# Record scatters over 128 partitions instead of 125, and the type slots computed behind the last embedding chunk

## The diff under test

The scatters of the first order cover all 128 partitions. The three idle partitions get slots from an iota on GpSimd: partition 125 + i, column k points at row 416 * 128 + i + 3k of `rec_dst`, in the 25 * 128 rows behind the blocks that are read. Two clears of the slot tables go from VectorE. The work on the node types is cut in two: the one-hot part runs at chunk 36 instead of 38, and the slots are computed after chunk 39.

```diff
             pool.iota(jrow, [[1, NB]], base=0, channel_multiplier=0, allow_small_or_imprecise_dtypes=True)
+            pool.iota(slot_e[0][:, :], [[P - EP, EC]], base=NB * P - EP, channel_multiplier=1)
             pool.drain()
...
                 ln1_vector(ve, c)
-                if c == NCK - 2:
+                if c == NCK - 4:
                     types_vector(ve)
+            type_slots_vector(ve)
             ve.drain()
...
                     pool.indirect_dma_start(
-                        rec_tab[0], bass.IndirectOffsetOnAxis(ap=slot_e[0][0:EP, c * CC + k:c * CC + k + 1].bitcast(U32), axis=0),
-                        RD[s][0][0:EP, k, :], None,
+                        rec_tab[0], bass.IndirectOffsetOnAxis(ap=slot_e[0][:, c * CC + k:c * CC + k + 1].bitcast(U32), axis=0),
+                        RD[s][0][:, k, :], None,
                     ).then_inc(sem(f"rd_sent{s}"), 16)
...
             ve.tensor_tensor(OHt, OHt, valid[:, :].unsqueeze(2).to_broadcast([P, NT, T1]), ALU.mult).then_inc(sem("placed_oh"), 1)
+
+        def type_slots_vector(ve):
+            t_row = iotaz[:, 0:T1]
             place_vector(ve, "t", OHt, T1, TOTt, INCt, EXCt)
...
-            ve.memset(slot_e[0][:, :], 1 << 20)
-            ve.memset(slot_e[1][:, :], 1 << 20)
             ve.wait_ge(sem("ids"), 32)
```

## What the kernel has to compute

```python
x = x + gnn0(layernorm(x), src, dst, edge_weight)          # segment_sum(weight * x[src], dst), then two linears
x = x + moe(layernorm(x))
x = x + gnn1(layernorm(x), node_type, edge_index, edge_attr)
x = x + ffn(layernorm(x))

def gnn1(x, node_type, edge_index, edge_attr):
    row, col = edge_index
    K, Q, V = (typed_linear(x, W, b, node_type) for W, b in ...)   # 19 node types
    e0, e1, e2 = (cos(log(edge_attr[:, i] + 1)[:, None] * w_time + b_time) for i in range(3))
    ...                                                            # softmax over col, and over row, then segment sums
```

## Where the time went without the edit

| what | value |
|---|---|
| time, median of 3 runs | 4085.5 us (4084.53 to 4089.46) |
| the profiled execution | 4087.57 us, span of its records 4085.8 us |
| busy over the span | GpSimd 2878.1 us (70%), TensorE 2617.9 (64%), VectorE 2409.5 (59%), ScalarE 1721.1 (42%) |
| busy in 200 to 300 us | GpSimd 79.58 us, VectorE 32.48, ScalarE 25.17, TensorE 0.00 |
| scatters of the first order, all 400 | 484.7 us busy, 166.3 us of idle time just ahead of them, first at 58.1 us, last at 663.2 us |
| scatters of the second order, all 400 | 487.4 us busy (353.0 + 134.4), from 1210 us on |

### Profiler output for the unedited kernel

One profiled execution on the slowest core, in us unless ns is written; L12 is line 12 of the kernel. 1 busy time (PEld: TensorE's weight loads), 2 busy tenths in 40 slices (PEclk: granted clock), 3 DMA queues, 4 the chain that ended last, 5 costly groups with the idle time before them and its releaser, 6 DMA issues.

```text
span 4085.8 us, 51421 instructions
## 1 busy us (share of the span) xinstructions
PE 2617.9 (64%) x13633; PEld 1807.7 (44%) x13735; DVE 2409.5 (59%) x5005; ACT 1721.1 (42%) x4345; POOL 2878.1 (70%) x2661
## 2 busy tenths in 40 slices
PE   5200002555556598077888877997777778996697
PEld 1000001433346365033455556886444447884456
DVE  7533444555544011533999995556999995665453
ACT  2222220000002111213666665776666667884451
POOL 4777777777768788767777775998777754555640
PEclk5555555677777799588999998998999999997799
DMA  5444445833344565377999996777999885664300
GB/s 168 135 131 130 134 148 102 267 105 105 105 98 139 179 202 170 99 238 223 289 276 274 274 248 154 205 199 196 276 276 272 270 239 139 174 171 124 92 1 32
DMA packets 805880, 720.83 MB, mean 176 GB/s; under 512 B 424290, under 2 KB 700364, under 8 KB 805469
## 3 DMA queue, kind: packets, MB, share of 16 engines
q1 hardware_dynamic: 645116, 399.08, 34.4%
q0 software_dynamic: 153536, 315.11, 27.2%
q10 hardware_dynamic: 6944, 3.34, 0.3%
HBM read 482.09 MB, written 241.99 MB: 177 GB/s over the span
## 4 chain that ended last, share of the span: by engine, by line
DVE 21%; POOL 19%; PE 13%; issue 12%; DVEq 6%; ACT 5%; DMA 5%; ACTq 1%; POOLq 0%; SPq 0%
DVE META L1423 11%; POOL rec_src L564 11%; PE ps L668 5%; DVE AR L1443 5%; DVEq L1439 4%; POOL AR L1661 4%; ACT AR L1717 3%; ACT AR L1719 2%; DVE BIGR L648 1%; DMA AR<-kv_tab,META 1%; PE ps L2433 1%; ACTq L1718 1%; PE ps L1471 1%; DMA v_dst<-AR 1%; DMA AR<-typ_x 1%
## 5 line engine op out<-in xcount | busy, mean ns | idle before, releaser
L1392 POOL DMA_INDIRECT AR<-kv_tab,META x832 | 791.6, 951 | 268.4 <-issue 247.7
L536 POOL DMA_INDIRECT rec_dst<-AR,slot_e x400 | 484.7, 1212 | 166.3 <-issue 166.0
L1423 DVE TENSOR_REDUCE META<-ps 128x8 f32<-128x1024 f32 x416 | 507.5, 1221 | 17.2 <-PE ps L1523 1.1
L1661 POOL TENSOR_TENSOR AR<-AR 128x896 f32<-128x896 f32 x208 | 352.1, 1693 | 234.5 <-ACT AR L1726 231.6
L668 PE MATMUL ps<-AR 128*128 128x256 f32 x832 | 301.6, 527 | 297.5 <-issue 212.4
L622 POOL DMA_INDIRECT AR<-xn_tab,META x416 | 397.1, 955 | 131.4 <-issue 118.6
L1626 DVE TENSOR_TENSOR BIGR<-BIGR,ps 128x260 f32 x832 | 353.8, 425 | 227.2 <-PE ps L1700 142.5
L1700 PE MATMUL ps<-AR 128*128 128x260 f32 x1664 | 418.0, 394 | 11.5 <-POOL AR L1661 5.4
L564 POOL DMA_INDIRECT rec_src<-AR,slot_e x290 | 353.0, 1217 | 92.0 <-issue 87.7
L668 PEld LDWEIGHTS ps<-AR 128*128 128x128 f32 x832 | 209.1, 263 | 390.8 <-issue 344.5
L1521 PE MATMUL ps<-AR,identb 128*128 128x512 bf16 x832 | 349.7, 420 | 10.9 <-issue 5.4
(11 more groups left out here) (432 smaller groups left out, 5788.8 us busy)
## 6 DMA issues: line engine op xcount, KB each, us to landing
v_dst<-AR SPq DMA_DIRECT2D x104, 384.0 KB, 4.2
AR<-v_dst SPq DMA_DIRECT2D x104, 384.0 KB
v_src<-AR SPq DMA_DIRECT2D x104, 384.0 KB, 5.1
AR<-v_src SPq DMA_DIRECT2D x104, 384.0 KB
AR<-in_W_qvk SPq DMA_DIRECT2D x44, 608.0 KB
rec_raw<-AR SPq DMA_DIRECT2D x40, 640.0 KB, 3.3
AR<-rec_dst SPq DMA_DIRECT2D x104, 192.0 KB
AR<-rec_src SPq DMA_DIRECT2D x104, 192.0 KB
```

The source lines that it names most:

```text
L536: pool.indirect_dma_start(rec_tab[0], bass.IndirectOffsetOnAxis(ap=slot_e[0][0:EP, c * CC + k:c * CC + k + 1].bitcast(U32), axis=0), RD[s] ...
L1392: pool.indirect_dma_start(KVR[s][:, u, 0:KV], None, kv_tab, bass.IndirectOffsetOnAxis(ap=META[o][:, g * U + u, 0:1].bitcast(U32), axis=0)) ...
L1423: ve.tensor_reduce(BMALL[o][:, g * U + 2 * half:g * U + 2 * half + 2, :].rearrange("p b h -> p (b h)"), PSA[:, 2048 + 1024 * half:3072 + 1 ...
L1661: pool.tensor_tensor(v, v, VB[s][:, :, D:SROW].unsqueeze(3).to_broadcast([P, U, H1, DK]), ALU.mult).then_inc(sem("pv"), 1)
```

## A guess before measuring

GpSimd's 400 back-to-back record scatters were taken to bound the kernel where the change acts; their saving of 83 to 94 us, taken as 89, from 4085.5 us gave about 3997 us, range 3984 to 4012 us.

## Timing with the edit

Change in run time: -2.4%.

| | before | after |
|---|---|---|
| median of 8 runs each | 4088.84 us (4084.53 to 4090.14) | 3989.77 us (3985.19 to 3995.43) |
| span of the profiled execution | 4085.8 us | 3986.8 us |
| GpSimd busy over the span | 2878.1 us | 2779.2 us |
| scatters of the first order, 400 in all | 484.7 us | 393.9 us |

The kernel is faster: the ratio of after to before is 0.976, with a 95% interval of 0.975 to 0.9771, or about 99 us (94 to 102 by the interval). The forecast was 3997 us with a range of 3984 to 4012 us.

The account below looks back on a forecast made before the run.

Parts of the forecast that it names:

- GpSimd sets the stage's pace, and every scatter's saving counts: First order's record scatters, 58 to 664 us: GpSimd sends 400 back to back, one every 1.49 us; saving 83 to 94 us.
- The price taken from other lines: Record scatter, 1.187 us, priced from a moe_in scatter (0.979 us) and xn_tab gather (0.953 us): each saves 0.21 to 0.23 us.
- The partition count as the cause: Record scatters: 125 partitions instead of 128 taken as why they last longer, though direction and row width differ among compared lines.
- Added rows cost little on the queue: GpSimd's DMA queue: three added rows per scatter, 512 B each, are little against what the queue moves.
- Everything behind starts earlier by what the stage saves: Stages after the record scatters: all start earlier by the stage's saving, 89 us off 4085.5 us.
- The type slots stay hidden: VectorE at the stage's end: moved type work stays hidden; idle wait for metadata shrinks from 32 to about 25 us.
- VectorE's and ScalarE's round stays under 12.6 us: Each chunk of the scatter stage: their own round, about 9 us without the wait, stays below ten scatters' new 12.6 us.
- The strongest way to the other side: Record scatters: something other than 125 partitions causes the 1.19 us; pace stays, time near 4086 us; chance within 0.2% 0.03.

## Looking back

### Why the prediction was right, and which term was too small

The forecast was 3997 us and the kernel took 3989.77 us, a gain of 99 us where 89 had been summed. Of the 10 us between them, 2.6 are the scatters' own saving. The other 7 to 8 lie behind the stage and are uncertain by some 3 us: the median of the kernel before was 4088.84 us in these eight runs, 4085.5 in the three that the forecast started from and 4085.82 in fifteen later ones.

- **GpSimd sets the stage's pace, and every scatter's saving counts.** Right. Before the change 400 record scatters of 125 partitions went back to back, one every 1.49 us; after it they go every 1.26 us, and the last one starts 90.9 us earlier. This is the main cause: a scatter costs GpSimd 0.958 us instead of 1.187 us, and 400 x 0.229 us = 91.6 us. With the scatters changed and the type work left where it was, the kernel took the same 3989.76 us.
- **The price taken from other lines.** The saving was put at 0.21 to 0.23 us, from a scatter and a gather of 128 partitions elsewhere in the kernel (0.979 and 0.953 us). It measured 0.229, at the upper end, next to the gather.
- **The partition count as the cause.** Right, but said too loosely: it isn't that 125 is less than 128. In scatters appended behind the changed kernel's work, 126 and 120 partitions took 0.98 and 0.99 us, 125 took 1.18, 124 took 1.31 and 127 took 2.54 us. The count's largest divisor up to 16 sorts them (14 and 15, 5, 4, 1). The packets show the split: 125 rows went in five shares of 25, 127 in one. With 127 partitions in place of 128 the changed kernel took 4873.47 us, nearly a fifth longer than the kernel before. The Trainium skill, page "DMA: Bandwidth & Descriptors", section "Why a DMA increments its semaphore by 16 and not by 1", states that a transfer is spread over the largest number of DMA engines up to 16 that divides the slowest dimension of both sides, and that 127 partitions get one; it names some direct copies issued from GpSimd as an exception. The durations and packets of the indirect scatters here agree with that rule; that it is the spread over engines that costs GpSimd its time was not shown by itself, since the small packets that come with it (16, 60 and 256 a scatter for 128, 125 and 127) rank the same.
  The changed kernel holds a control of its own: its scatters of the second order still cover 125 partitions, and they kept nearly their time, 1.181 us at the median against 1.187 before.

```profile
L566 POOL DMA_INDIRECT rec_src<-AR,slot_e x290: 1172/1181/2534, 1116.3 to 1726.0; - x145
```

- **Added rows cost little on the queue.** The three rows of 512 B that each scatter gains were held to be little. Right, and too cautious: the queue sent 48 packets fewer per scatter in spite of them, and a scatter lands in 2.3 us instead of 3.2.
- **Everything behind starts earlier by what the stage saves.** This is the term that was mis-sized: the stages behind were given nothing of their own. They gave 4 to 8 us, by which of the two larger sets of runs of the kernel before is taken. Before and after, the first gather of the first layer is 91.7 us apart, the first scatter of the node-type projections 96.0 us, the end 99.0 us. Part of it repeats: the first layer's 416 gathers took 394.5 us of GpSimd together instead of 397.1, and from the first to the last of them 520.0 us instead of 522.6. With the type work put back the gathers gave the same 394.5 us, and with 127 partitions 394.2, so this gain doesn't come from covering 128 partitions; with the type work moved alone they stayed at 397.4. Why unchanged gathers cost less is open. The rest is spread: from the first scatter of the projections to the first gather of the attention the profiled executions took 159.3 us before, 155.0 after and 162.9 with the type work put back. That last execution, the slowest of its five, ended only 90.0 us earlier than the one before, though the kernel's median is that of the changed kernel.
- **The type slots stay hidden.** Right for the stage: VectorE idles 16.25 us for the metadata, down from 32.41. The forecast of about 25 us left out that the slots now stand behind the last chunk's clamp; with the type work put back the idle time was 25.01. In the kernel before, with scatters of 125, moving the type work alone did give 2 to 9 us, which the forecast didn't have and no trace explains; with scatters of 128 it gave nothing that can be told.
- **VectorE's and ScalarE's round stays under 12.6 us.** Their own work on a chunk was put at about 9 us, below ten of the faster scatters. Right: in the chunks read, at 402 to 415 us, VectorE still waits 5.7 us for a scatter to land.
- **The strongest way to the other side**, that the 1.19 us belong to the record scatters and not to 125 partitions, is refuted by scatters of 128 and 125 partitions into another table: 0.96 and 1.18 us.

### What to carry to other kernels

Where indirect DMAs of GpSimd pace a stage, price each by its line and compare lines of different partition counts: counts of 64, 96, 112 and 128 cost 0.91 to 0.96 us here, and 127 cost 2.54. Padding a count with idle partitions that write to unused rows can pay, but the count to pad to is one that divides well, not the nearest. In this kernel the 400 scatters of the second order still cover 125 partitions, and their line holds 11% of the span in the chain of work that ended last, as much as any line; the same padding was not tried there. Before such a change, look whether another engine's round is close behind the new pace; here VectorE still had 5.7 us to spare in a chunk.

### What the runs showed of the hardware that was not expected

- **A scatter of 127 partitions costs more than its own duration.** With 127 partitions a scatter took 272 packets (125: 80, 128: 32) and landed in 7.4 us (125: 3.2, 128: 2.3), and GpSimd sat idle another 250 us over 400 scatters, in gaps of 5 to 11 us ahead of every tenth. The Trainium skill, page "DMA: Bandwidth & Descriptors", section "Anatomy of one DMA — SWDGE (gpsimd) path", calls descriptor generation a small part of a DMA's fixed cost. How much of GpSimd's time is descriptor generation the traces don't show; but in a stream of small scatters that time, 0.96 to 2.55 us each, was the stage's limit.
- **A long VectorE add holds GpSimd's scatter up.** In five of the six kernels traced, one scatter in the stage took 6.6 to 7.7 us. Each time it started during VectorE's add of two SBUF operands over 128 x 6400 (6.83 us) and ended behind it, though the add stands at 538 us in one kernel and at 633 us in another. With 127 partitions the scatter that started during the add took 4.45 us instead of 2.55 and ended behind it too. The timeline of the kernel before has the add, which ended at 629.02 us, and the scatters around it; the clear of 5.69 us from 630.38 us held nothing up:

```profile
620.90 1.19 POOL L536 DMA_INDIRECT rec_dst<-AR,slot_e  x1 [0.30 <-issue]
...
622.19 6.83 DVE L627 TENSOR_TENSOR X<-X,XNW 128x6400 f32<-128x6400 f32 x1
622.39 7.68 POOL L536 DMA_INDIRECT rec_dst<-AR,slot_e  x1 [0.30 <-issue]
...
630.38 1.18 POOL L536 DMA_INDIRECT rec_dst<-AR,slot_e  x1 [0.30 <-issue]
```

  After the change the add runs from 546.66 us and a scatter from 547.51 to 554.32 us. So some 6 us of GpSimd's stage go to this add, before and after; a kernel with the add outside the stage was not run. The Trainium skill, page "GPSIMD Engine Reference", section "8. Key points", says that GpSimd shares SBUF interfaces with VectorE and contends with VectorE instructions of two SBUF inputs; the traces agree.
